# Decoder layer on one core: the normalised tokens of the context stage transposed by DMA instead of by TensorE

## The chip, the cores and the metric

The kernel runs on one core of one Trainium2 chip. The metric is the device time of one execution in microseconds (us); less is better. The engines are named as the profile names them: PE (TensorE), DVE (VectorE), ACT (ScalarE), POOL (GpSimd) and SP (the engine that issues all DMAs of this kernel).

## What is computed

A pre-norm decoder layer over 4 x 1024 tokens of 1024 values, f32 in and out: causal attention, then a product of the normalised tokens with a matrix per batch (both rounded to an fp8 grid), then a mixture-of-experts layer with one shared expert matrix, 16 routing weights and a top-k choice of tokens for each expert. The part that the change touches is the second half:

```python
x = x + attention(layernorm(x))                                # 32 tiles of 128 tokens
x = x + (fp8(layernorm(x)) @ fp8(ctx)) + mask                  # "context product", one ctx per batch
xf = layernorm(x)                                              # x3 in the kernel
S = softmax(xf @ router_w + router_b)                          # 16 experts
G, idx = top_k(S.T, 256)                                       # tokens of each expert
y = zeros.at[idx].add(G[..., None] * (xf[idx] @ expert_w + expert_b))
x = x + y
```

Since all experts share one matrix, the kernel computes z = xf @ expert_w once for each token and multiplies it by the sum of the token's gates. Products that need f32 accuracy are made of f16 parts: high and low part of each operand, three matmuls for one product.

## The kernel before

The program is written out by engine: five blocks, each a list in a fixed order, with semaphores between them. After attention come three stages.

**Context stage.** A loop over slots `s` of one token tile each (32 tiles, `NT`). Tile g goes through the slots as a pipeline. ACT scales the tile (`scale_tokens`, L1194), DVE rounds it (`magic`, `round_tokens`, L1670 to L1681), SP transposes it by DMA into `xqT` (L634), PE multiplies it (`ctx_product`, L924), DVE adds the result to the tile (`residual2`, L1690) and takes its moments (`moments2`, L1696, L1699), ACT takes the root (`deviation2`, L1198), DVE makes the factors (`norm_factors2`, L1705 to L1709), ACT writes the normalised tile `x3` in f32 (`normalise2`, L1204). PE then transposes x3 by eight 128x128 products with the identity into two PSUM banks (`x3_transposes`, L932), ACT copies them to the high f16 part of `x3T` (`x3T_high`, L1211, two instructions) and DVE subtracts to get the low part (`x3T_low`, L1715, two instructions). `router(g)` (L942) and the expert products read x3T.

**Expert products.** 32 tiles of 16 steps; a step is three matmuls (L960 to L962). `EARLY` = 7 steps are done in each slot from slot `FIRST_E` = 4 on, split around `ctx_product` and `router`; ACT moves each finished half of z to `z_sb` (`evacuate_z`, L1220). `x3T` and `z_sb` share one ring of `SLOTS` = 28 places; the z of the first `SPILL` = 5 tiles go to DRAM (`spill`, L627).

**Top-k and the end.** When the last router is done, DVE and PE run a softmax and a search of 30 rounds for the thresholds. PE has the rest of the expert products in its list: 8 steps before the softmax's transposes (L983), 4 in each round, the rest after the gates. Then, tile by tile in `final_order`, POOL adds the expert bias to z (L1887), DVE multiplies by the gate and adds (L1812), SP stores the tile. The spilled tiles come back through one buffer `zl` (L665): the load of the next waits for the output of the one before it, and they stand at every third place of `final_order`.

SP's list in the context stage is, for each tile: load of the tile four further on (`turn`, L541), store of x2 (L617), transpose of xq (L634), now and then a mask row (L548), once the 2 MB of batch 3's matrix (`load_batch`, L544), and a spill.

Of the kernel before, what the change touches and what calls it, by code (L numbers as in the profile page):

```python
# [27 lines left out]
P = 128  # L28
# [34 lines left out]
UNITS = NARROW * PAIRS + (QT - NARROW) * HEADS  # L63
SLOTS = 28
SPILL = 5
STEPS = 16
EARLY = 7
FIRST_E = 4


def decoder_layer(nc, x, ctx_w, mask, wq, bq, wk, bk, wv, bv, wo, router_w, router_b, expert_w, expert_b, out):
# [9 lines left out]
    with ExitStack() as ctx:  # L81
# [93 lines left out]
        w_e = at("w_e", [P, 2, DT, D], F16, R0)  # L175
        x3T = at("x3T", [P, SLOTS, 2, DT, P], F16, R0 + 32 * KB)
        z_sb = at("z_sb", [P, SLOTS, D], F32, R0 + 32 * KB)
        w_st = at("w_st", [P, 4, D], F32, R0 + 88 * KB)
# [151 lines left out]
        x2_stored = [sem(f"x2_stored{j}") for j in range(4)]  # L330
        x3T_done = sem("x3T_done")
        x3T_hi = sem("x3T_hi")
        x3T_lo = sem("x3T_lo")
        router_done = sem("router_done")
# [123 lines left out]
        assert len(mag_n) == NT + DT  # L458
        final_order = [5, 6, 0, 7, 8, 1, 9, 10, 2, 11, 12, 3, 13, 14, 4] + list(range(15, NT))
        from_dram = [g for g in final_order if g < NT - 4]  # L460
# [12 lines left out]
        def _(sp):  # L473
# [155 lines left out]
            def transpose_xq(g):  # L629
# [4 lines left out]
                sp.dma_start(xqT[g % 2][:], xq[:], transpose=True).then_inc(xqT_loaded, 16)  # L634

            for g in range(2):
                transpose_xq(g)
# [3 lines left out]
            for g in range(NT - 4):  # L641
                turn(g, g % 4, g // 4 + 1)
                store_x2(g + 1, (g + 1) % 4)
                transpose_xq(g + 3)
                if g % QT == QT - 3:
                    sp.wait_ge(x1b_ready, g + 3)
                    load_mask(g // QT + 1)
                if g == 2 * QT - 1:
                    sp.wait_ge(y_done, 2 * QT)
                    load_batch(3)  # L650
                if spilled < SPILL and z_slot_of(spilled) <= g + 2:
                    spill(spilled)
                    spilled += 1
# [12 lines left out]

            transpose_xq(NT - 1)
            sp.wait_ge(y_done, NT)
            sp.wait_ge(x1b_ready, NT)
# [3 lines left out]
            for n in range(4):  # L673
                load_x2l(n)
            sp.wait_ge(x3T_done, 2 * NT)
            sp.wait_ge(z_spilled, SPILL * 16)
# [18 lines left out]
        def _(pe):  # L695
# [231 lines left out]

            def x3_transposes(g):
                pe.wait_ge(x3_ready, g + 1)
                for c in range(2):  # L930
                    for d in range(4):
                        last = nc.tensor.transpose(ps[:, X3_BANK + c, d * P:(d + 1) * P],  # L932
                                                   x3[:, (4 * c + d) * P:(4 * c + d + 1) * P], id_f[:])
                    last.then_inc(x3T_done, 1)

            def router(g):
                pe.wait_ge(x3T_lo, 2 * g + 2)
# [10 lines left out]
            def expert_steps(count):  # L948

                for n in range(step[0], min(step[0] + count, NT * STEPS)):  # L950
                    g, half, d = n // STEPS, n % STEPS // DT, n % DT
                    if d == 0:
                        if half == 0:
                            pe.wait_ge(x3T_lo, 2 * g + 2)
# [12 lines left out]
            pe.wait_ge(we_lo, DT)  # L967
            for s in range(NT + 3):
                if 2 <= s < NT + 2:
                    x3_transposes(s - 2)  # L970
                if s >= FIRST_E:
                    expert_steps(EARLY // 2)
                if s < NT:
                    ctx_product(s)
                if s >= 3:
                    router(s - 3)
                if s >= FIRST_E:
# [28 lines left out]
        def _(act):  # L1006
# [193 lines left out]
            def normalise2(g):  # L1200
                act.wait_ge(x2_ln, g + 1)
                if g == 0:
                    act.wait_ge(x1_stored[1], NT // 2 * 16)
                A(x3[:], x1l[:, g % 4, :], ACT.Identity, scale=rs[:], bias=nb[:]).then_inc(x3_ready, 1)  # L1204

            def x3T_high(g):
                if g >= SLOTS - 1:
                    act.wait_ge(z_spilled, (g - SLOTS + 2) * 16)
                for c in range(2):
                    act.wait_ge(x3T_done, 2 * g + c + 1)  # L1210
                    A(x3T[:, x3_slot(g), 0, 4 * c:4 * c + 4, :].rearrange("p t q -> p (t q)"), ps[:, X3_BANK + c, :], ACT.Copy)\  # L1211
                        .then_inc(x3T_hi, 1)

# [10 lines left out]
            scale_tokens(0)  # L1224
            for s in range(NT + 3):
                if s + 1 < NT:
# [5 lines left out]
                if 2 <= s < NT + 2:  # L1232
                    x3T_high(s - 2)
                if 1 <= s < NT + 1:
                    deviation2(s - 1)

            steps = (NT + 3 - FIRST_E) * EARLY + 8
            act.wait_ge(soft_sum, 1)
# [8 lines left out]
        def _(dve):  # L1247
# [462 lines left out]

            def x3T_low(g):
                for c in range(2):
                    dve.wait_ge(x3T_hi, 2 * g + c + 1)
                    own = lambda hl: x3T[:, x3_slot(g), hl, 4 * c:4 * c + 4, :].rearrange("p t q -> p (t q)")
                    V.tensor_tensor(own(1), ps[:, X3_BANK + c, :], own(0), ALU.subtract).then_inc(x3T_lo, 1)  # L1715

# [7 lines left out]
            round_tokens(0)  # L1724
            for s in range(NT + 4):
                if s >= 4:
                    logits(s - 4)
                if s + 1 < NT:
# [7 lines left out]
                if 2 <= s < NT + 2:  # L1736
                    x3T_low(s - 2)
                if 1 <= s < NT + 1:
# [17 lines left out]
            V.tensor_tensor(lg[:], lg[:], per_expert(lmx[:]), ALU.subtract).then_inc(soft_sum, 1)  # L1756
            dve.wait_ge(x3T_done, 2 * NT)
            V.tensor_reduce(of_e[:], id_f[:].rearrange("p (j e) -> p e j", e=E), AX_X, ALU.add)
# [156 lines left out]
```

## Time and profile before

| | us |
|---|---|
| median of 3 runs (2235.6 to 2236.24) | 2236.01 |
| the profiled execution | 2233.02 |
| its span, first to last instruction | 2231.2 |
| busy over the span: PE, DVE, ACT, POOL | 2068.7, 1824.7, 1322.6, 422.4 |

The last three lines belong to one execution, the first to others. Busy times are means over stages with different limits; the context stage lies at about 1703 to 2003 us of the span, the top-k rounds at 2028 to 2110, the outputs from 2123 to the end.

### The profile page before, as it was taken

To read this page: it belongs to the slowest core of one execution; us is meant where nothing else is said; L and a number is where in the kernel's file an instruction comes from. 1 tells how busy PE (TensorE), PEld (TensorE's weight loads), DVE (VectorE), ACT (ScalarE), POOL (GpSimd) and SP (SyncE) were. 2 spreads that over 40 slices of the span, in tenths; PEclk is the share of its full clock that TensorE was granted. 3 is DMA by queue.
4 is the path that set the end of the run, shared out by engine and by line. 5 is a ranking of instruction groups with operands and counts; after the bars stand their busy time and mean duration, and the time that the engine had idled before them with its cause. 6 is when DMAs were issued, how large, how long until landed. Compare 5 with 4: busy or idle time off the path is not lost.

```text
span 2231.2 us, 45986 instructions
## 1 busy us (share of the span) xinstructions
PE 2068.7 (93%) x18402; PEld 1276.5 (57%) x18402; DVE 1824.7 (82%) x3572; ACT 1322.6 (59%) x2866; POOL 422.4 (19%) x313
## 2 busy tenths in 40 slices
PE   4989999998999999889999999999995999999997
PEld 3545566665556666646666664666662455555543
DVE  7658989987788888778888866779997999994569
ACT  5456667766677777666777756677883444442111
POOL 0000000002323221133223112323130000002059
PEclk8989999999999999999999999999998999999999
DMA  7024443323432322224322212324315456530087
GB/s 294 1 71 109 114 109 89 91 74 71 116 81 63 86 55 61 77 62 119 82 63 77 62 49 62 81 67 153 87 44 172 146 181 200 152 112 35 1 294 272
DMA packets 212807, 230.68 MB, mean 103 GB/s; under 512 B 162032, under 2 KB 162160, under 8 KB 212592
## 3 DMA queue, kind: packets, MB, share of 16 engines
q1 hardware_dynamic: 212592, 227.73, 35.4%
q8 instruction: 145, 2.38, 0.4%
q14 instruction: 70, 0.57, 0.1%
HBM read 130.17 MB, written 59.77 MB: 85 GB/s over the span
## 4 chain that ended last, share of the span: by engine, by line
PE 43%; DVE 31%; ACT 9%; issue 7%; DMA 2%; SPq 1%; POOL 0%; DVEq 0%; ACTq 0%
DVE pT L1459 5%; PE ps L795 4%; DVE unread L1443 3%; PE ps L731 3%; PE ps L733 3%; PE ps L732 3%; PE ps L960 3%; PE ps L961 2%; PE ps L962 2%; PE ps L760 2%; PE ps L763 2%; PE ps L924 2%; ACT prob L1070 2%; DVE x2l L1812 2%; PE ps L828 2%
## 5 line engine op out<-in xcount | busy, mean ns | idle before, releaser
L1070 ACT ACTIVATE prob<-ps,ebias,sc 128x512 f32<-128x512 f32 (+7 forms) x512 | 424.9, 835 | 126.9 <-DVE unread L1443 104.1
L1459 DVE SCALAR_TENSOR_TENSOR pT<-ps,pT 128x384 f16<-128x384 f32 (+2 forms) x640 | 351.5, 591 | 72.0 <-ACT pT L1084 70.6
L1084 ACT ACTIVATE pT<-ps 128x384 f16<-128x384 f32 (+2 forms) x640 | 300.9, 525 | 84.6 <-PE ps L795 81.7
L1443 DVE TENSOR_SCALAR_CACHE_REDUCE unread<-ps,sc 128x640 fp8e4<-128x640 f32 (+3 forms) x256 | 275.0, 1074 | 53.9 <-PE ps L763 52.6
L760 PE MATMUL ps<-k_sb,q_sb 128*128 128x512 f16 (+3 forms) x768 | 251.2, 329 | 18.8 <-DVE k_sb L1393 8.6
L795 PE MATMUL ps<-id_f,prob 128*128 128x128 f32 x1664 | 234.6, 277 | 26.0 <-DVE pT L1459 24.7
L763 PE MATMUL ps<-k_sb,q_sb 128*128 128x512 f16 (+3 forms) x768 | 247.7, 328 | 0.0
L803 PE MATMUL ps<-v_sb,pT 128*128 128x64 f16 x2304 | 242.3, 193 | 5.7 <-ACT o_sb L1092 4.6
L804 PE MATMUL ps<-v_sb,pT 128*128 128x64 f16 x2304 | 242.5, 193 | 0.0
L805 PE MATMUL ps<-v_sb,pT 128*128 128x64 f16 x2304 | 242.5, 193 | 0.0
L803 PEld LDWEIGHTS ps<-v_sb,pT 128*128 128x128 f16 x2304 | 209.5, 98 | 51.1 <-ACT o_sb L1092 8.9
L804 PEld LDWEIGHTS ps<-v_sb,pT 128*128 128x128 f16 x2304 | 205.6, 98 | 40.9
L731 PE MATMUL ps<-xT,wT 128*128 128x512 f16 x576 | 222.3, 386 | 4.4 <-DVE wT L1331 3.8
L732 PE MATMUL ps<-xT,wT 128*128 128x512 f16 x576 | 221.8, 385 | 0.0
L733 PE MATMUL ps<-xT,wT 128*128 128x512 f16 x576 | 221.4, 384 | 0.0
L1092 ACT ACTIVATE o_sb<-ps,rinv 128x64 f32<-128x64 f32 x512 | 132.9, 314 | 143.7 <-PE ps L805 125.0
L795 PEld LDWEIGHTS ps<-id_f,prob 128*128 128x128 f32 x1664 | 185.0, 141 | 55.4 <-DVE pT L1459 41.8
L805 PEld LDWEIGHTS ps<-v_sb,pT 128*128 128x128 f16 x2304 | 205.9, 98 | 0.0
L828 PE MATMUL ps<-woT,oT 128*128 128x512 f16 x512 | 194.9, 381 | 6.4 <-ACT qt L1041 2.5
L829 PE MATMUL ps<-woT,oT 128*128 128x512 f16 x512 | 194.8, 380 | 0.0
L830 PE MATMUL ps<-woT,oT 128*128 128x512 f16 x512 | 194.7, 380 | 0.0
L962 PE MATMUL ps<-w_e,x3T 128*128 128x512 f16 x512 | 194.0, 379 | 0.0
(237 smaller groups left out, 4327.9 us busy)
## 6 DMA issues: line engine op xcount, KB each, us to landing
cx<-in_ctx_dram SPq DMA_DIRECT2D x64, 512.0 KB, 4.4
x<-in_x_dram SPq DMA_DIRECT2D x32, 512.0 KB, 3.7
x_dram<-x SPq DMA_DIRECT2D x32, 512.0 KB, 3.3
x1l<-x_dram SPq DMA_DIRECT2D x32, 512.0 KB, 3.3
x_dram<-x1l SPq DMA_DIRECT2D x29, 512.0 KB, 2.6
x2l<-x_dram SPq DMA_DIRECT2D x28, 512.0 KB, 5.3
out_dram<-x2l SPq DMA_DIRECT2D x28, 512.0 KB, 3.9
xa<-in_x_dram SPq DMA_DIRECT2D x24, 512.0 KB, 4.4
```

What stands on the lines that cost most here:

```text
L731: mm(bank, wT[:, 0, d, cols], xT[:, 0, d, toks], start=(d == 0), stop=False)
L732: mm(bank, wT[:, 0, d, cols], xT[:, 1, d, toks], start=False, stop=False)
L760: mm(bank, q, k_sb[:, j, 0, c:c + n], start=True, stop=False)
L763: last = mm(bank, q, k_sb[:, j, 1, c:c + n], start=False, stop=True)
L795: last = nc.tensor.transpose(psT[:, blocks.start + n, :], prob[:, g % 2, k * P:(k + 1) * P], id_f[:])
L803: mm(o, own(0, t), v_sb[:, t, 0, vc], start=(t == 0), stop=False)
L804: mm(o, own(0, t), v_sb[:, t, 1, vc], start=False, stop=False)
L805: last = mm(o, own(1, t), v_sb[:, t, 0, vc], start=False, stop=(t == i))
L1070: A(prob[:, slot, 512 * j:512 * j + width], src, ACT.Exp, scale=col(CEXP), bias=ebias[:, slot, j:j + 1], accum_out=rsum[:, h:h + 1]).then_ ...
L1084: A(pT[:, slot, 0, keys, :], psT[:, blocks, :], ACT.Copy, scale=P_SCALE).then_inc(pT_hi, 1)
L1443: V.tensor_scalar(unread[:, 0:(i + 1) * P], flat(src)[:, 0:(i + 1) * P], col(NEXP), LIMIT, ALU.mult, ALU.min, accum_out=ebias[:, slot, 0:1 ...
L1459: V.scalar_tensor_tensor(out=pT[:, slot, 1, keys, :], in0=psT[:, blocks, :], scalar=P_SCALE, in1=pT[:, slot, 0, keys, :], op0=ALU.mult, op ...
```

## The change

PE no longer transposes x3. ACT copies x3 to the high f16 half of a new row buffer `x3hl` (128 x 2048), DVE subtracts into its low half, and SP transposes the whole of it by one DMA of 128x16x128 into x3T. x3 and x3hl are single buffers, so ACT now waits for the low part of the tile before (`x3_lo`) before it writes x3, and for the transpose of the tile before (`x3T_loaded`) before it writes x3hl. The router of a tile runs one slot later, the loop has one slot more (`NT + 4`), expert steps start in slot 5 and are eight a slot; the ring has 27 places and six z go to DRAM.

```diff
-SLOTS = 28
-SPILL = 5
+SLOTS = 27
+SPILL = 6
-EARLY = 7
-FIRST_E = 4
+EARLY = 8
+FIRST_E = 5
-        final_order = [5, 6, 0, 7, 8, 1, 9, 10, 2, 11, 12, 3, 13, 14, 4] + list(range(15, NT))
+        final_order = [6, 7, 0, 8, 9, 1, 10, 11, 2, 12, 13, 3, 14, 15, 4, 16, 17, 5] + list(range(18, NT))
+            def transpose_x3(g):
+                sp.wait_ge(x3_lo, g + 1)
+                if g >= SLOTS - 1:
+                    sp.wait_ge(z_spilled, (g - SLOTS + 2) * 16)
+                sp.dma_start(x3T[:, x3_slot(g), :, :, :].rearrange("p h t q -> p (h t) q"),
+                             x3hl[:].rearrange("p h d -> p (h d)"), transpose=True).then_inc(x3T_loaded, 16)
                 transpose_xq(g + 3)
+                transpose_x3(g)
...
-            for s in range(NT + 3):
-                if 2 <= s < NT + 2:
-                    x3_transposes(s - 2)
+            for s in range(NT + 4):
                 if s >= FIRST_E:
                     expert_steps(EARLY // 2)
                 if s < NT:
                     ctx_product(s)
-                if s >= 3:
-                    router(s - 3)
+                if s >= 4:
+                    router(s - 4)
                 if s >= FIRST_E:
                     expert_steps(EARLY - EARLY // 2)
...
+                else:
+                    act.wait_ge(x3_lo, g)
                 A(x3[:], x1l[:, g % 4, :], ACT.Identity, scale=rs[:], bias=nb[:]).then_inc(x3_ready, 1)
+            def x3_high(g):
+                act.wait_ge(x3_ready, g + 1)
+                if g:
+                    act.wait_ge(x3T_loaded, 16 * g)
+                A(x3hl[:, 0, :], x3[:], ACT.Copy).then_inc(x3_hi, 1)
...
+            def x3_low(g):
+                dve.wait_ge(x3_hi, g + 1)
+                V.tensor_tensor(x3hl[:, 1, :], x3[:], x3hl[:, 0, :], ALU.subtract).then_inc(x3_lo, 1)
```

SP's list around the load of batch 3's matrix (`wq_3`), before: x1l is the load of a later token tile, `x_dram<-x1l` the store of x2.

```order
341 L541 DMA x1l<-x_dram 128x1024
342 L617 DMA x_dram<-x1l 128x1024
343 L634 DMA_TRANSPOSE xqT_129<-xq 128x8x128
344 L544 DMA wq_3_125<-wq_dram 128x8x1024
345 L541 DMA x1l<-x_dram 128x1024
346 L617 DMA x_dram<-x1l 128x1024
```

And now, at the same place of the program:

```order
356 L542 DMA x1l<-x_dram 128x1024
357 L618 DMA x_dram<-x1l 128x1024
358 L635 DMA_TRANSPOSE xqT_130<-xq 128x8x128
359 L642 DMA_TRANSPOSE x3T<-x3hl 128x16x128
360 L545 DMA wq_3_126<-wq_dram 128x8x1024
361 L628 DMA z_dram<-z_sb 128x1024
362 L542 DMA x1l<-x_dram 128x1024
363 L618 DMA x_dram<-x1l 128x1024
```

The transpose of x3 stands ahead of the matrix, and the sixth spill has come to stand between the matrix and the next token tile.

ACT's list in one slot of the steady part, before (`rq` is the scaled tile, `x_131` is x3, `sd` the root):

```order
1549 L1194 ACTIVATE rq<-x1l,nbx,rsx 128x1024
1550 L1204 ACTIVATE x_131<-x1l,nb,rs 128x1024
1551 L1220 ACTIVATE z_sb<-ps,sc 128x512
1552 L1211 ACTIVATE x3T<-ps 128x512 x2
1553 L1198 ACTIVATE sd<-mv,eps 128x1
```

And now (`x_132` is x3):

```order
1561 L1195 ACTIVATE rq<-x1l,nbx,rsx 128x1024
1562 L1207 ACTIVATE x_132<-x1l,nb,rs 128x1024
1563 L1221 ACTIVATE z_sb<-ps,sc 128x512
1564 L1213 ACTIVATE x3hl<-x_132 128x1024
1565 L1199 ACTIVATE sd<-mv,eps 128x1
```

The copies from PSUM are replaced, in the same place, by one copy of x3 to the row buffer; the root of the next tile stands behind it.

## Rows read from the trace of the kernel before

**Rows 1.** Busy time by engine (with instruction counts) in two slots, PE clock, DMA share, GB/s

```profile
1903.93:1922.45 18.52, 18.52 (x125) 9.84 (x123) 18.18 (x32) 8.66 (x12) 0.00 (x0) 1.00 0.46 142
```

**Rows 2.** Timeline of DVE in one slot: start, duration, engine, line, operation

```profile
1861.04 1.23 DVE L1715 TENSOR_TENSOR x3T<-ps,x3T 128x512 f16<-128x512 f32 x2
1862.19 0.15 DVE L1705 RECIPROCAL rs<-sd 128x1 f32<-128x1 f32 x1
...
1862.70 1.21 DVE L1685 TENSOR_TENSOR x1l<-x1l,mask_b 128x1024 f32<-128x1024 f32 x1
1863.83 0.18 DVE L1719 TENSOR_REDUCE lg<-ps 128x16 f32<-128x32 f32 x1
...
1865.26 1.28 DVE L1690 SCALAR_TENSOR_TENSOR x1l<-ps,sc,x1l 128x1024 f32<-128x1024 f32 x1
...
1870.29 1.24 DVE L1715 TENSOR_TENSOR x3T<-ps,x3T 128x512 f16<-128x512 f32 x2
```

**Rows 3.** Timeline of PE in the same slot

```profile
1861.74 0.55 PE L942 MATMUL ps<-rw,x3T 128*128 128x32 f16 x16
1862.14 0.38 PE L960 MATMUL ps<-w_e,x3T 128*128 128x512 f16 x1
...
1864.73 1.04 PE L932 MATMUL ps<-id_f,x 128*128 128x128 f32 x8
1865.61 0.38 PE L960 MATMUL ps<-w_e,x3T 128*128 128x512 f16 x1
...
1867.55 3.62 PE L924 MATMUL ps<-wq,xqT 128*128 128x512 bf16 x16
...
1871.00 0.55 PE L942 MATMUL ps<-rw,x3T 128*128 128x32 f16 x16
```

**Rows 4.** Source view of L1384: durations of one instruction in ns, min/median/max

```profile
L1384 DVE SCALAR_TENSOR_TENSOR xhl<-xa,xhl x24: 1215/1217/3404, 153.9 to 1309.1; 128x1024 f16<-128x1024 f32 x24
```

**Rows 5.** Source view of L634, transposes of 128x1024: issue time, then time to landing

```profile
L634 SPq DMA_TRANSPOSE xqT<-xq x32: 1232/1238/1557, 1709.6 to 1990.8; - x32
...
DMA to landing us min/median/max: 3.0/3.1/6.8
```

**Rows 6.** Source view of L514, transposes of 128x512: time to landing

```profile
DMA to landing us min/median/max: 2.4/2.5/5.7
```

**Rows 7.** Windows around the first xq transpose, with no other DMA in flight

```profile
1710.00:1713.00 3.00, 0.10 (x1) 0.13 (x2) 2.06 (x3) 0.83 (x1) 0.00 (x0) 0.50 0.46 87
```

**Rows 8.** Groups by line: busy us, mean ns of one, idle before

```profile
L1211 ACT ACTIVATE x3T<-ps 128x512 f16<-128x512 f32 x64 | 34.8, 594 | 29.1 <-PE ps L932 29.1
```

**Rows 9.** Timeline of ACT in the same slot, its idle time before in brackets

```profile
1870.40 0.29 ACT L1198 ACTIVATE sd<-mv,eps 128x1 f32<-128x1 f32 x1 [3.95 <-DVE mv L1699]
```

**Rows 10.** Timeline around the load of batch 3's matrix

```profile
1870.25 0.57 SPq L544 DMA_DIRECT2D wq<-wq_dram  x1
...
1873.33 0.32 SPq L541 DMA_DIRECT2D x1l<-x_dram  x1
...
1882.77 1.24 ACT L1194 ACTIVATE rq<-x1l,nbx,rsx 128x1024 f32<-128x1024 f32 x1 [2.83 <-DMA x1l<-x_dram]
...
1884.04 0.69 DVE L1670 TENSOR_SCALAR rq<-rq 128x1024 int32<-128x1024 int32 x1 [1.53 <-ACT rq L1194]
```

**Rows 11.** Timeline at the end of the context stage

```profile
1987.07 1.28 DVE L1690 SCALAR_TENSOR_TENSOR x1l<-ps,sc,x1l 128x1024 f32<-128x1024 f32 x1
...
2027.35 0.60 PE L983 MATMUL ps<-id_f,pr 128*128 128x128 f32 x4
```

**Rows 12.** Timeline of POOL from the gates to the end

```profile
2134.47 2.35 POOL L1887 TENSOR_TENSOR zl<-zl,eb_b 128x1024 f32<-128x1024 f32 x1 [111.37 <-DMA zl<-z_dram]
...
2168.47 2.34 POOL L1887 TENSOR_TENSOR zl<-zl,eb_b 128x1024 f32<-128x1024 f32 x1 [2.42 <-DMA zl<-z_dram]
2170.77 54.96 POOL L1887 TENSOR_TENSOR z_sb<-z_sb,eb_b 128x1024 f32<-128x1024 f32 x17
```

**Rows 13.** Source view of L962, last matmul of a step: first and last start

```profile
L962 PE MATMUL ps<-w_e,x3T x512: 377/379/379, 1745.3 to 2219.3; 128*128 128x512 f16 x171
```

More of the change, by code:

```diff
@@ L175, in decoder_layer @@
         w_e = at("w_e", [P, 2, DT, D], F16, R0)
-        x3T = at("x3T", [P, SLOTS, 2, DT, P], F16, R0 + 32 * KB)
-        z_sb = at("z_sb", [P, SLOTS, D], F32, R0 + 32 * KB)
+        x3hl = at("x3hl", [P, 2, D], F16, R0 + 32 * KB)
+        x3T = at("x3T", [P, SLOTS, 2, DT, P], F16, R0 + 36 * KB)
+        z_sb = at("z_sb", [P, SLOTS, D], F32, R0 + 36 * KB)
         w_st = at("w_st", [P, 4, D], F32, R0 + 88 * KB)
@@ L330, in decoder_layer @@
         x2_stored = [sem(f"x2_stored{j}") for j in range(4)]
-        x3T_done = sem("x3T_done")
-        x3T_hi = sem("x3T_hi")
-        x3T_lo = sem("x3T_lo")
+        x3_hi = sem("x3_hi")
+        x3_lo = sem("x3_lo")
+        x3T_loaded = sem("x3T_loaded")
         router_done = sem("router_done")
@@ L667, in _ @@
             transpose_xq(NT - 1)
+            for g in range(NT - 4, NT):
+                transpose_x3(g)
             sp.wait_ge(y_done, NT)
@@ L674, in _ @@
                 load_x2l(n)
-            sp.wait_ge(x3T_done, 2 * NT)
             sp.wait_ge(z_spilled, SPILL * 16)
@@ L926, in ctx_product @@
                 last.then_inc(y_done, 1)
[L928 to L934, printed above, removed]
             def router(g):
-                pe.wait_ge(x3T_lo, 2 * g + 2)
+                pe.wait_ge(x3T_loaded, 16 * g + 16)
                 if g:
@@ L953, in expert_steps @@
                         if half == 0:
-                            pe.wait_ge(x3T_lo, 2 * g + 2)
+                            pe.wait_ge(x3T_loaded, 16 * g + 16)
                         if g:
@@ L1203, in normalise2 @@
                     act.wait_ge(x1_stored[1], NT // 2 * 16)
+                else:
+                    act.wait_ge(x3_lo, g)
                 A(x3[:], x1l[:, g % 4, :], ACT.Identity, scale=rs[:], bias=nb[:]).then_inc(x3_ready, 1)
[L1206 to L1212, printed above, removed]
+            def x3_high(g):
[3 more added lines that the diff above has]
+                A(x3hl[:, 0, :], x3[:], ACT.Copy).then_inc(x3_hi, 1)
             halves = [0]
@@ L1224, in _ @@
             scale_tokens(0)
-            for s in range(NT + 3):
+            for s in range(NT + 4):
                 if s + 1 < NT:
@@ L1232, in _ @@
                 if 2 <= s < NT + 2:
-                    x3T_high(s - 2)
+                    x3_high(s - 2)
                 if 1 <= s < NT + 1:
                     deviation2(s - 1)
-            steps = (NT + 3 - FIRST_E) * EARLY + 8
+            steps = (NT + 4 - FIRST_E) * EARLY + 8
             act.wait_ge(soft_sum, 1)
@@ L1709, in norm_factors2 @@
                 V.tensor_scalar(nb[:], mv[:, 0:1], rs[:], -1.0, ALU.mult, ALU.mult).then_inc(x2_ln, 1)
[L1711 to L1715, printed above, removed]
+            def x3_low(g):
+                dve.wait_ge(x3_hi, g + 1)
+                V.tensor_tensor(x3hl[:, 1, :], x3[:], x3hl[:, 0, :], ALU.subtract).then_inc(x3_lo, 1)
             def logits(g):
@@ L1724, in _ @@
             round_tokens(0)
-            for s in range(NT + 4):
-                if s >= 4:
-                    logits(s - 4)
+            for s in range(NT + 5):
+                if s >= 5:
+                    logits(s - 5)
                 if s + 1 < NT:
@@ L1736, in _ @@
                 if 2 <= s < NT + 2:
-                    x3T_low(s - 2)
+                    x3_low(s - 2)
                 if 1 <= s < NT + 1:
@@ L1756, in _ @@
             V.tensor_tensor(lg[:], lg[:], per_expert(lmx[:]), ALU.subtract).then_inc(soft_sum, 1)
-            dve.wait_ge(x3T_done, 2 * NT)
+            dve.wait_ge(x3_lo, NT)
             V.tensor_reduce(of_e[:], id_f[:].rearrange("p (j e) -> p e j", e=E), AX_X, ALU.add)
```

## The prediction

> **What bounds it now.** I read the busy times by stage first, then one slot of the steady context stage on each engine, then the end. In the two slots of [rows 1] PE is busy for all of 18.52 us and DVE for 18.18 of them: the stage has two limits at almost the same height. The timelines show the same. DVE's list repeats after 1870.29 - 1861.04 = 9.25 us [rows 2], PE's after 1871.00 - 1861.74 = 9.26 us [rows 3], and neither row set has an idle time in brackets. So taking work from PE alone moves the stage only down to DVE's list, and the reader should look for what the change takes from DVE. From the end of the stage to the gates PE alone sets the pace, its list being full. From the gates on POOL does: the reader sees 17 adds in 54.96 us [rows 12], 3.23 us each, with no wait in between, and before that an add that waits for each reload of a spilled tile.
>
> **PE in a slot.** Pieces from [rows 3]: router 1862.14 - 1861.74 = 0.40; four steps 1864.73 - 1862.14 = 2.59, so 0.6475 a step; the eight transposes 1865.61 - 1864.73 = 0.88; context product 1871.00 - 1867.55 = 3.45. Before: 0.40 + 7 x 0.6475 + 0.88 + 3.45 = 9.26. After: 0.40 + 8 x 0.6475 + 3.45 = 9.03. PE is then 0.2 us shorter than DVE and no longer the limit.
>
> **DVE in a slot.** Two subtractions of 512 from PSUM become one of 1024 from SBUF. The pair holds DVE from 1861.04 until the next instruction starts at 1862.19, 1.15 us [rows 2]. The new one has the shape of L1384, 1.217 us [rows 4]; an SBUF instruction of 1.21 us holds DVE for 1863.83 - 1862.70 = 1.13 us [rows 2]. I take 0.02 us a slot. The slots that PE paced (some 12, after the matrix load) gain 0.01 more. Over about 30 slots this is **-0.7 us**.
>
> The trace puts the pair at 1.15 us. The Trainium skill (Perfetto Trace Analysis, Optimizing Scalar/DVE Operations) gives a cost per instruction of about 125 ns on PSUM and 60 ns on SBUF; an estimate by it is 1.32 us for the pair and 1.13 for the single one, 0.19 us a slot and some 6 us in all, and the sum below would be about +3 instead of +8.4. The row does not show it, and I go by the row.
>
> **ACT and the new transposes.** Two copies of 0.594 us [rows 8] become one of about 1.2; nothing moves by that, as ACT idles 3.95 us in a slot before its root [rows 9]. What is new is the wait of x3_high for the transpose of the tile before. The DMA of 128x2048 is not in the trace. Landing takes 2.5 us for 512 columns [rows 6] and 3.1 for 1024 [rows 5]: 0.6 for each 512, so 4.3 us for 2048. From the other side, two transposes of 1024 one behind the other are 1.24 (issue) + 1.24 + 3.1 = 5.6 us. I take 4.3, being the continuation of two sizes of the same instruction. Issue: 1.24 us; its work on the 16 DMA engines: 0.46 x 3.0 = 1.38 us for 1024 [rows 7], so 2.8 us a slot, which lifts the DMA share from 0.46 [rows 1] to 0.46 + 2.8/9.25 = 0.76. The queues stay open on average.
>
> In the times of the slot shown: the low part would be done at 1870.29 + 1.24 = 1871.53, the transpose lands at 1875.9 (1877.1 by the upper bound), x3_high must start by 1879.54 - 1.2 = 1878.3 so that DVE's next subtraction is not late. Slack 2.4 us (1.2). Queued behind x3_high on ACT is the root of the next tile, for which DVE's norm_factors2 waits, so beyond 6.8 us of landing every slot would grow. On SP the transpose is issued from 1871.53 to 1872.8, before the next token load at 1873.33 [rows 10]. No cost in an ordinary slot.
>
> **The load of batch 3's matrix.** Here the DMA queue is full already. Before, the matrix is issued at 1870.25, the next token load at 1873.33, and that lands 9.4 us later: ACT starts at 1882.77, DVE has idled 1.53 us [rows 10]. After, SP reaches the matrix only when the x3 transpose ahead of it is issued, at 1872.8, 2.55 us later, and the sixth spill stands between matrix and token load: 512 KB at 142 GB/s / 0.46 = 309 GB/s [rows 1] is 1.7 us. The token load lands up to 4.3 us later, and as the wait is already uncovered, all of it can reach DVE. Lower bound 0, if the queue drains as before. I take the side of the upper one: **+3.5 us**. Mask rows and the other spills stand behind the transpose too and push the token load by 1 to 3 us, but it is not waited for there.
>
> **The end of the stage.** One slot more, and eight steps instead of seven. Before, from the x2 of tile 29 (1987.07 + 1.28 = 1988.35) to the softmax transposes at 2027.35 it is 39.0 us [rows 11], with PE behind DVE. After, PE is ahead and starts tile 30's product at that moment. Its list then holds 2 products, 6 routers and 4 + 4 + 4 + 4 x 8 + 8 = 52 steps: 6.9 + 2.4 + 33.7 = 43.0 us. **+4.0 us**. The transpose of tile 31 lands some 6 us before its router. The top-k rounds keep four steps each, so they cost the same.
>
> **The outputs.** Reloads of spilled tiles start POOL's adds at 2134.47 and, three later, at 2168.47: 11.33 us for a round of three outputs [rows 12]. A sixth spill turns three outputs of 3.23 us, 9.70 together, into one more such round: **+1.6 us**. The 31 expert steps fewer that are left after the loop (20 us of PE) buy nothing here: PE's last step starts at 2219.3 [rows 13], while POOL works without a wait until 2170.77 + 54.96 = 2225.7.
>
> **Sum:** -0.7 + 3.5 + 4.0 + 1.6 = +8.4 us. On the profiled execution's 2233.0 that is 2241.4; the runs shown have their median 3 us above that execution, 2236.0, so I predict **2244.4 us**. A difference of 0.2%, 4.5 us, is about what a measurement can tell from none here.
>
> **Rivals.**
> - *Late transposes.* Landing takes more than 6.8 us in each slot, since the new DMA shares the queues with token load, store and xq transpose; L634 shows single landings of 6.8 [rows 5]. Then ACT's wait paces the stage: at 7.5 us 0.7 us a slot, 30 slots, +21, so 2265; at 8.7 us (twice 4.3) +57. Against it: medians of 2.5 and 3.1 in the same stage and in attention. 13%.
> - *DVE gains more.* An instruction of 1024 from PSUM takes 1.28 us, from SBUF 1.21 [rows 2]; if each of the pair pays this 0.07 and the new one doesn't, a slot loses 0.12 us more, 3.6 over 30: 2240.8. It shows as a DVE list of about 9.1 us. With a cheap matrix load it ends within 0.2%. 17%. The rule of the Trainium skill named above (Perfetto Trace Analysis, Optimizing Scalar/DVE Operations) would make this gain larger still.
> - *Faster: the products set the end.* If the outputs waited for z, 31 steps moved into slots would take 20 us from the end: 2244.4 - 20 = 2224. For it: PE ends only some 6 us before POOL. Against: POOL's list has no wait for z. It decides if POOL idles for ACT's z_sb. 10%.
> - The sum as above: 60%, with a range of its own of 2240 to 2250.
>
> **How the numbers follow.** Slower by over 0.2% (above 2240.5): nearly all of the main case, the late transposes, and half of the second rival: 0.74. Within 0.2%: the other half, and a main case whose matrix load costs nothing (8.4 - 3.5 = +4.9, at the edge): 0.16. Faster: 0.10. The range for 8 in 10 is 2238 to 2260: it takes in the main case with its unknown costs at both bounds, the second rival, and half of the first.
>
> **What would show it.** Right: DVE's list repeats after 9.2 us in a slot with no wait at x3_low; PE has small gaps; x3T lands 4 to 5 us after issue; a DVE idle of 4 to 6 us once, at the matrix load; 43 us from tile 29's x2 to the softmax transposes; five reloads of some 11 us, then 14 adds of 3.2. Wrong: ACT waiting for the DMA of x3T in each slot; slots clearly under 9.2; POOL waiting for z, or outputs that run faster once PE is done earlier.

## The result, and the profile of the changed kernel

The changed kernel takes 2250.94 us (median of 4 runs, 2247.79 to 2255.12), the kernel before 2235.81 (4 runs, 2234.74 to 2236.24): the ratio is 1.0068, with a 95% interval of 1.0055 to 1.008. It is slower by 15.1 us. The prediction was 2244.4 within 2238 to 2260, so sign and range hold, and the forecast was 6.5 us short. The main case's own range, 2240 to 2250, was just left.

The profiled execution of the changed kernel takes 2249.36 us, 16.3 more than that of before. Three of these lie ahead of the change: tile 0's x2 begins at 1721.25 us against 1718.22, after attention that nobody touched. Over all kernels run here that instant scatters between 1716.6 and 1723.3; the mean clock granted up to it lies between 0.974 and 0.978 and does not follow it (0.977 at both ends). So I cut every execution at the same four events and count from tile 0's x2: the start of tile 29's x2, of the softmax's transposes, of the gate products, and the end.

| us | before | after | difference | predicted |
|---|---|---|---|---|
| tile 0's x2 to tile 29's (the slots) | 268.85 | 272.17 | +3.3 | -0.7 + 3.5 |
| to the softmax's transposes (end of the stage) | 40.28 | 48.17 | +7.9 | +4.0 |
| to the gate products (search rounds) | 94.84 | 94.89 | 0 | 0 |
| to the end (outputs) | 109.01 | 111.12 | +2.1 | +1.6 |
| sum | 512.98 | 526.35 | +13.4 | +8.4 |

**The steady slot.** The first fence is the window view of two slots after, against [rows 1]; columns as there.

```profile
1904.00:1922.36 18.36, 18.36 (x115) 8.79 (x114) 18.02 (x28) 8.85 (x11) 0.00 (x0) 1.00 0.78 201
```

Two slots take 18.36 us where they took 18.5, and the DMA share is 0.78 where it was 0.46. The next rows are PE's timeline in a slot shortly after the matrix load; they answer to [rows 3].

```profile
1904.21 3.62 PE L935 MATMUL ps<-wq,xqT 128*128 128x512 bf16 x16
...
1913.24 2.97 PE L935 MATMUL ps<-wq,xqT 128*128 128x512 bf16 x13
```

PE's list now repeats after 9.03 us, while PE catches up after the matrix. DVE's takes 9.18, as the next rows show: rows picked from the timeline after, from the last mask slot to the matrix load. They answer to [rows 2, 9, 10].

```profile
1857.95 0.88 SPq L549 DMA_DIRECT2D mask_b<-in_mask_Bx1xS_ff_dram  x1
1858.84 1.28 DVE L1691 SCALAR_TENSOR_TENSOR x1l<-ps,sc,x1l 128x1024 f32<-128x1024 f32 x1
...
1859.40 0.38 SPq L542 DMA_DIRECT2D x1l<-x_dram  x1
...
1863.86 1.17 DVE L1714 TENSOR_TENSOR x3hl<-x,x3hl 128x1024 f16<-128x1024 f32 x1
1864.95 0.16 DVE L1706 RECIPROCAL rs<-sd 128x1 f32<-128x1 f32 x1
...
1867.34 0.69 DVE L1671 TENSOR_SCALAR rq<-rq 128x1024 int32<-128x1024 int32 x1 [0.56 <-ACT rq L1195]
1868.68 1.28 DVE L1691 SCALAR_TENSOR_TENSOR x1l<-ps,sc,x1l 128x1024 f32<-128x1024 f32 x1
1870.29 1.06 ACT L1213 ACTIVATE x3hl<-x 128x1024 f16<-128x1024 f32 x1 [1.27 <-DMA x3T<-x3hl]
1873.70 1.17 DVE L1714 TENSOR_TENSOR x3hl<-x,x3hl 128x1024 f16<-128x1024 f32 x1
1874.90 1.76 SPq L642 DMA_TRANSPOSE x3T<-x3hl  x1
1876.70 1.14 SPq L545 DMA_DIRECT2D wq<-wq_dram  x1
1877.86 1.28 DVE L1691 SCALAR_TENSOR_TENSOR x1l<-ps,sc,x1l 128x1024 f32<-128x1024 f32 x1
...
1878.63 0.38 SPq L542 DMA_DIRECT2D x1l<-x_dram  x1
...
1891.04 0.69 DVE L1671 TENSOR_SCALAR rq<-rq 128x1024 int32<-128x1024 int32 x1 [5.24 <-ACT rq L1195]
1892.38 1.28 DVE L1691 SCALAR_TENSOR_TENSOR x1l<-ps,sc,x1l 128x1024 f32<-128x1024 f32 x1
```

Read the x2 rows (L1691) first. 1868.68 to 1877.86 is an ordinary slot, 9.18 us. 1858.84 to 1868.68 is 9.84: the token load stands behind a mask row and a spill, ACT waits for it and DVE 0.56 us for ACT. 1877.86 to 1892.38 is 14.52: the matrix load, with 5.24 us of idle DVE. ACT does wait for the transpose of the tile before (1870.29, 1.27 us), but the copy is done at 1871.35 and DVE comes to it only at 1873.70, so this wait costs nothing. The source view of the new transposes gives issue and landing:

```profile
L642 SPq DMA_TRANSPOSE x3T<-x3hl x32: 1317/1920/4435, 1735.9 to 2020.3; - x32
...
DMA to landing us min/median/max: 4.2/4.3/6.5
```

**The end of the stage** holds what the prediction did not see. Rows picked from the timeline after, which answer to [rows 11].

```profile
1993.42 1.28 DVE L1691 SCALAR_TENSOR_TENSOR x1l<-ps,sc,x1l 128x1024 f32<-128x1024 f32 x1
...
1999.64 22.46 SPq L642 DMA_TRANSPOSE x3T<-x3hl  x4
2022.20 1.00 SPq L682 DMA_DIRECT2D eb_b<-in_L_ffn_expert_b_dram  x1
...
2027.46 4.66 POOL L1886 TENSOR_TENSOR z_sb<-z_sb,eb_b 128x1024 f32<-128x1024 f32 x2 [321.56 <-DMA eb_b<-in_L_ffn_expert_b_dram]
2030.46 2.20 DVE L1752 SCALAR_TENSOR_TENSOR lg<-lg,sc,rb_b 128x512 f32<-128x512 f32 x1
2033.80 2.53 POOL L1886 TENSOR_TENSOR zl<-zl,eb_b 128x1024 f32<-128x1024 f32 x1 [1.68 <-DMA zl<-z_dram]
2034.63 1.80 DVE L1759 COPY same_e<-of_e 128x128 f32<-128x128 f32 x1
2036.30 4.68 POOL L1886 TENSOR_TENSOR z_sb<-z_sb,eb_b 128x1024 f32<-128x1024 f32 x2
2036.46 2.33 DVE L1760 SCALAR_TENSOR_TENSOR before_e<-future,same_e 128x128 f32<-128x128 f16 x1
2039.12 0.69 DVE L1765 TENSOR_REDUCE sd<-pr 128x32 f32<-128x512 f32 x1
2040.23 1.30 DVE L1767 TENSOR_TENSOR pr<-pr,sd 128x512 f32<-128x512 f32 x1
2041.59 0.66 PE L984 MATMUL ps<-id_f,pr 128*128 128x128 f32 x4 [3.61 <-DVE pr L1767]
```

And the bias load and the same small instructions in the kernel before:

```profile
2002.83 0.34 SPq L670 DMA_DIRECT2D eb_b<-in_L_ffn_expert_b_dram  x1
...
2024.16 0.23 DVE L1760 COPY same_e<-of_e 128x128 f32<-128x128 f32 x1
2024.42 0.29 DVE L1761 SCALAR_TENSOR_TENSOR before_e<-future,same_e 128x128 f32<-128x128 f16 x1
...
2026.16 0.69 DVE L1768 TENSOR_TENSOR pr<-pr,sd 128x512 f32<-128x512 f32 x1
```

PE's list is longer, as predicted: 48.17 - 3.61 = 44.56 against 40.28, which is +4.3. On top of it PE now waits 3.61 us for the softmax. SP issues the last four x3 transposes ahead of the load of the expert bias, which therefore goes out at 2022.20 instead of 2002.83. POOL's five adds of the bias start when it lands, and they now run beside the softmax on DVE, whose small instructions on SBUF become many times longer: the copy 1.80 us instead of 0.23, L1760 2.33 instead of 0.29. In the kernel before one instruction of the softmax met an add in this way (L1756, 2.01 us, where the same instruction takes 0.69 after), and PE did not wait for it.

**The outputs**, POOL's timeline after, answer to [rows 12].

```profile
2148.45 2.35 POOL L1886 TENSOR_TENSOR zl<-zl,eb_b 128x1024 f32<-128x1024 f32 x1 [107.47 <-DMA zl<-z_dram]
...
2194.73 2.34 POOL L1886 TENSOR_TENSOR zl<-zl,eb_b 128x1024 f32<-128x1024 f32 x1 [2.63 <-DMA zl<-z_dram]
2197.03 45.02 POOL L1886 TENSOR_TENSOR z_sb<-z_sb,eb_b 128x1024 f32<-128x1024 f32 x14
```

Five reloads start adds here (a sixth came ahead of the search), a round takes (2194.73 - 2148.45) / 4 = 11.57 us, then come 14 adds of 3.22 without a wait. POOL sets the end as before, but not alone: an add by itself takes 2.35 us and DVE's gate product (L1811) 1.28, while here they take 3.32 and 3.36 at the median, and the pair repeats after 3.29. So the two engines take turns on these tiles, before and after the change; this is read from the durations, as no run gives the adds to another engine.

### The profile page after: what moved, and what is told of

It reads as the page before. It is cut to its first block, busy times and chain, and to the rows that moved or that the text cites. A ratio compares the mean times of both kernels' runs of the same rounds, so it can differ in the third digit from the quotient of the medians.

```text
span 2247.6 us, 45506 instructions
## 1 busy us (share of the span) xinstructions
PE 2047.3 (91%) x18146; PEld 1246.6 (55%) x18146; DVE 1823.9 (81%) x3540; ACT 1321.9 (59%) x2834; POOL 419.6 (19%) x313
## 3 DMA queue, kind: packets, MB, share of 16 engines
q8 instruction: 143, 2.34, 0.4%
## 4 chain that ended last, share of the span: by engine, by line
PE 42%; DVE 29%; ACT 9%; issue 7%; DMA 4%; SPq 1%; POOL 1%; DVEq 0%; ACTq 0%; POOLq 0%
DVE pT L1460 5%; PE ps L806 4%; DVE unread L1444 3%; PE ps L742 3%; PE ps L744 3%; PE ps L743 3%; PE ps L963 3%; PE ps L964 3%; PE ps L965 3%; PE ps L771 2%; PE ps L774 2%; PE ps L935 2%; ACT prob L1071 2%; PE ps L839 2%; PE ps L840 2%
```

## The experiments

My theory after the result: three costs of about equal size, on SP's queue (matrix and mask slots), in PE's list at the end, and in the late bias; and nothing bought by the eighth step, since POOL sets the end. The rivals: the transposes themselves load the DMA queues so that every slot suffers; the sixth spill, not the transposes, makes the load of the matrix late; the changed kernel would win if only its tail were repaired. Each ratio is against runs of the kernel before made beside that run, whose medians lie between 2233.84 and 2235.16. Times "from x2" are those of the table, of the profiled execution.

**Bias ahead of the last two transposes.** SP issues bias, four x2 tiles and the first spilled z between the transposes of tiles 29 and 30.

```diff
-            for g in range(NT - 4, NT):
+            for g in range(NT - 4, NT - 2):
                 transpose_x3(g)
             sp.wait_ge(y_done, NT)
...
             load_zl(0)
+            for g in range(NT - 2, NT):
+                transpose_x3(g)
```

> The changed kernel with SP issuing the expert bias, the x2 tiles and the first spilled tile ahead of the last two x3 transposes instead of behind them. Theory 1 (moved load): SP's list made the bias wait for the last transpose (issued at 2022 us instead of 2003), so POOL's five adds fell on the softmax and slowed DVE, and PE waited 3.6 us for it. Then PE's wait ahead of the softmax transposes goes to under 0.5 us, DVE's long softmax instructions fall back to 0.3 to 0.9 us, and the kernel gains about 3.6 us. Rival (the chain is late anyway): the softmax is late because the last router runs one slot later; then PE still waits about 3 us and the time stays within 1 us.

Measured: 2249.43 us, ratio 1.0067 (1.0054 to 1.0079), about that of the changed kernel (1.0068). The wait before the softmax's transposes is gone, as the theory says, but the end of the stage still takes 46.60: the four x2 tiles (2 MB) now delay the transpose of tile 30, DVE's last subtraction waits 8.4 us for ACT's copy, which waits for the row buffer, and PE waits for the logits. The edit only moved the queueing.

**Only the small loads ahead.** The same, but with the x2 tiles behind the transposes.

```diff
             sp.dma_start(eb_b[:], row(expert_b).partition_broadcast(P)).then_inc(eb_loaded, 16)
-            for j in range(4):
-                sp.wait_ge(x2_stored[j], (NT // 4 - 1) * 16)
-            for n in range(4):
-                load_x2l(n)
             sp.wait_ge(z_spilled, SPILL * 16)
             load_zl(0)
+            for g in range(NT - 2, NT):
+                transpose_x3(g)
+            for j in range(4):
+                sp.wait_ge(x2_stored[j], (NT // 4 - 1) * 16)
+            for n in range(4):
+                load_x2l(n)
```

> The changed kernel with only the expert bias and the first spilled tile issued ahead of the last two x3 transposes; the four x2 tiles stay behind them. In the first form of this experiment PE's wait for the softmax went from 3.61 us to nothing, but the 2 MB of x2 delayed the x3 transposes and a router waited. Theory 1: without the x2 loads in front, the stretch from tile 29's x2 to the softmax transposes is 48.2 - 3.6 = 44.6 us. Rival (the DMA queue is the limit there whatever is loaded): it stays at 46 us or more.

Measured: 2244.52 us, ratio 1.0048 (1.0031 to 1.0064). Its timeline at the end of the stage:

```profile
2006.26 0.98 SPq L682 DMA_DIRECT2D eb_b<-in_L_ffn_expert_b_dram  x1
...
2010.83 5.35 POOL L1888 TENSOR_TENSOR z_sb<-z_sb,eb_b 128x1024 f32<-128x1024 f32 x2 [307.20 <-DMA eb_b<-in_L_ffn_expert_b_dram]
...
2031.41 0.23 DVE L1761 COPY same_e<-of_e 128x128 f32<-128x128 f32 x1
2031.68 0.29 DVE L1762 SCALAR_TENSOR_TENSOR before_e<-future,same_e 128x128 f32<-128x128 f16 x1
...
2036.06 0.60 PE L986 MATMUL ps<-id_f,pr 128*128 128x128 f32 x4
```

With POOL done before the softmax starts, the same instructions take 0.23 and 0.29 again, PE does not wait, and the end of the stage takes 44.40. So 44.4 is PE's list by itself (43.1 from the end of tile 29's x2; 43.0 was predicted), and the late bias costs the other 3.8. With its tail repaired the kernel is still 0.5% slower than the one before, so the last rival named above falls.

**The changed kernel again**, unchanged, beside these runs, to see how much its executions differ.

> The changed kernel as it is, on the chip of the runs beside it, as their base. Both theories: some 15 us over the kernel before, with the same three long slots, 3.6 us of PE waiting for the softmax, and about 526 us from the first x2 to the end; the part ahead of the first x2 may differ by a few us from one execution to the next.

Measured: 2253.3 us, ratio 1.0087 (1.0064 to 1.011). Slots and end of the stage repeat (272.05, 48.56), but the rounds take 97.38 instead of 94.89. This is where the 2.5 us are, in PE's timeline from the softmax's transposes on and then in the window view (columns as in [rows 1]):

```profile
2042.13 1.12 PE L984 MATMUL ps<-id_f,pr 128*128 128x128 f32 x4 [4.01 <-DVE pr L1767]
2043.04 0.63 PE L963 MATMUL ps<-w_e,x3T 128*128 128x512 f16 x1
2043.47 0.63 PE L964 MATMUL ps<-w_e,x3T 128*128 128x512 f16 x1
```

```profile
2042.10:2047.10 5.00, 4.96 (x14) 2.37 (x15) 0.98 (x4) 0.60 (x1) 0.00 (x0) 0.50 0.00 0
2047.30:2050.30 3.00, 3.00 (x17) 1.56 (x16) 1.36 (x6) 0.00 (x0) 0.00 (x0) 1.00 0.00 0
```

PE was idle for its 4.01 us, and the granted clock is 0.50 (1.2 GHz) for the next 5 us: matmuls follow each other after 0.43 us where they took 0.21. So the late bias is paid twice in this execution. It is not always so: of the six profiles in which PE idled 2.8 to 4.0 us here, three show the lower clock (this one, the run with the spill apart and the one with seven steps; their rounds take 97.38, 96.24, 96.57) and three do not (94.89 in the first). In the seven profiles without this wait, that of the kernel before among them, the rounds show no such loss (94.83 or 94.84, and 74.78 to 74.82 with three steps). This can account for a part of the changed kernel's wider scatter.

**Every spill one tile later**, meant to keep each of them off the place of a mask row or of the matrix.

```diff
-                if spilled < SPILL and z_slot_of(spilled) <= g + 2:
+                if spilled < SPILL and z_slot_of(spilled) <= g + 1:
```

> The changed kernel with each spill one tile later in SP's list, so that none shares a tile with a mask row or with batch 3's matrix. Theory 1 (spill ahead of the token load): the three slots that came out long (9.94, 9.84 and 14.52 us against 9.18) are long because a spill stands with a mask row or the matrix ahead of the token load. Then the two mask slots fall to 9.2 and the matrix slot by 1 to 2 us; 2 to 3.5 us in all. Rival (transpose work alone): the queues are late because of the x3 transposes themselves; then all three slots stay within 0.3 us.

Measured: 2246.76 us, ratio 1.0056 (1.0042 to 1.0069). The long slot goes from 14.52 to 14.03 us only:

```profile
1886.23 0.69 DVE L1671 TENSOR_SCALAR rq<-rq 128x1024 int32<-128x1024 int32 x1 [4.76 <-ACT rq L1195]
```

Of the two long mask slots the first becomes an ordinary one (9.94 to 9.18), the second stays (9.87). The half microsecond at the matrix is a net of two effects. The row that is needed for it is the x2 of the same tile in the kernel before:

```profile
1874.50 1.28 DVE L1690 SCALAR_TENSOR_TENSOR x1l<-ps,sc,x1l 128x1024 f32<-128x1024 f32 x1
```

Before, SP issues the matrix 4.25 us ahead of this x2 [rows 10]; after, 1.16 ahead (1876.70 against 1877.86): 3.1 us later. From the issue of the matrix to the rounding of the late tile (L1670, now L1671) it takes 13.79 us before, 14.34 after, and 12.86 in this run. So without the spill behind the matrix 1.5 us are saved. But the fifth spill has moved into the tile ahead of the matrix: from the issue of the x3 transpose there to that of the matrix it is 2.79 us instead of 1.80, and the matrix goes out only 0.17 ahead of x2, 1.0 later. The second rival is thus right for the smaller part: the larger one is the later issue, behind the x3 transpose. The second mask slot is the same case. The fifth spill has left the mask row's place, but the fourth has moved into the tile ahead of it: the x3 transpose between them takes 3.31 us to issue instead of 2.02, and the token load lands 7.24 us after x2, as before the edit (7.20). A mask row with no spill near it costs nothing: the third one has a slot of 9.19 in the changed kernel.

**The matrix in four pieces**, 512 KB behind each of four tiles.

```diff
-                if g == 2 * QT - 1:
-                    sp.wait_ge(y_done, 2 * QT)
-                    load_batch(3)
+                if 2 * QT - 1 <= g < 2 * QT + 3:
+                    k = 2 * (g - 2 * QT + 1)
+                    sp.wait_ge(y_done, 2 * QT)
+                    sp.dma_start(wq8[3][:, k:k + 2, :], wq_dram[3 * D + k * P:3 * D + (k + 2) * P, :]
+                                 .rearrange("(t p) n -> p t n", p=P)).then_inc(wq8_loaded[1], 16)
...
-                pe.wait_ge(wq8_loaded[b % 2], (b // 2 + 1) * 16)
+                pe.wait_ge(wq8_loaded[b % 2], 80 if b == 3 else (b // 2 + 1) * 16)
```

> The changed kernel with batch 3's matrix loaded in four pieces of 512 KB, one for each of four tiles, instead of 2 MB at once. Theory 1 (the queue is full only there): the long slot of 14.5 us falls to under 10, the next three may take 0.3 us more each: -4 to -5 us. Rival (the transposes and loads are slow to land for another reason, such as the matrix colliding with transposes whatever its size): the 5.3 us come back spread over the four slots.

Measured: 2245.81 us, ratio 1.0051 (1.0035 to 1.0068). The slots together take 269.01 instead of 272.17, as short as before; the long one is 10.77:

```profile
1886.26 0.69 DVE L1673 TENSOR_SCALAR rq<-rq 128x1024 int32<-128x1024 int32 x1 [1.48 <-ACT rq L1197]
```

The 2 MB in front of the token load are the cost, 3.75 us of the 5.3. I had expected the slot to fall below 10; the sixth spill and the first piece still stand ahead of one token load. The other three pieces, without a spill, have slots of 9.18 to 9.19.

**Seven steps a slot** in the changed kernel. The spills move with the products: the first now stands one tile behind the mask row.

```diff
-EARLY = 8
+EARLY = 7
```

> The changed kernel with seven expert steps a slot instead of eight, all else the same. Theory 1 (the products moved forward buy nothing, and those behind the last context product are on the path): the slots keep 9.18 us, since DVE sets them; the end of the stage loses five steps of 0.65, 3.2 us; PE ends some 17 us later after the gates but still ahead of POOL. About -3 us. Rival (PE work moved forward shortens the end): the outputs get slower when steps come back behind the gates; then the time goes up by 5 us or more.

Measured: 2246.68 us, ratio 1.0055 (1.0042 to 1.0067). The ordinary slot stays at 9.18, so the eighth step is free there and DVE is the limit. The slots together take 270.85, 1.3 less, because the two mask slots come out at 9.18 and 9.25; the first has lost its spill, while the second still has one. The end of the stage falls to 44.21, of which 2.78 is the wait: 41.43 of list against 44.56. The outputs take 110.0, not more than with eight. So the eighth step costs 3.1 us at the end of the stage and buys nothing later.

**Eight steps in the kernel before**, with PE's transposes.

```diff
-EARLY = 7
+EARLY = 8
```

> The kernel before with eight expert steps a slot and TensorE's transposes kept: one part of the change alone. Theory 1 (PE had no room): PE's slot of 9.26 us grows by one step, 0.65, to 9.9 in some 27 slots, and the end of the stage by 2 to 3 us: +18 to +20 us over the kernel before, nothing given back at the end. Rival (steps moved forward are given back behind the gates): within 5 us of the kernel before.

Measured: 2253.94 us, ratio 1.0084 (1.007 to 1.0098). Two routers in PE's timeline:

```profile
1903.37 0.55 PE L942 MATMUL ps<-rw,x3T 128*128 128x32 f16 x16
...
1913.27 0.56 PE L942 MATMUL ps<-rw,x3T 128*128 128x32 f16 x16
```

A slot takes 9.90 us, the sum of PE's pieces from [rows 3] (0.40 + 8 x 0.6475 + 0.88 + 3.45 = 9.91). So the DMA transposes do what the edit says: they make 0.88 us of room on PE. The outputs are no shorter (108.8) with the eighth step here either.

**Three steps in each search round, kernel before.** If PE's freed time is to count, PE has to be the limit somewhere. It is in the rounds: 2.73 us each with four steps.

```diff
-                expert_steps(4)
+                expert_steps(3)
                 pe.wait_ge(cnt_ready, n + 1)
```

> The kernel before with three expert steps in each top-k round instead of four, TensorE's transposes kept. Theory 1 (only the changed kernel has the room for it): the stretch up to the gates loses 20 us as in the changed kernel, but behind the gates PE then has 149 + 31 = 180 steps, 117 us, where POOL's outputs took 109 to the end; the end comes some 120 us behind the gates, so about 9 us of the 20 remain. Rival (the shorter rounds are worth the same in either kernel): 20 us less than the kernel before.

Measured: 2230.06 us, ratio 0.9981 (0.997 to 0.9992). The rounds take 74.78 us, 20 less, but the outputs 125.14, 16 more. POOL's timeline:

```profile
2197.37 2.35 POOL L1887 TENSOR_TENSOR z_sb<-z_sb,eb_b 128x1024 f32<-128x1024 f32 x1 [4.42 <-ACT z_sb L1220]
...
2218.09 2.34 POOL L1887 TENSOR_TENSOR z_sb<-z_sb,eb_b 128x1024 f32<-128x1024 f32 x1 [8.02 <-ACT z_sb L1220]
```

Here the products set the end: POOL waits for each of the last three z, and its adds and DVE's gate products then take 2.35 and 1.28 us, since they no longer meet. With seven steps a slot, most of what the rounds give up comes back after the gates.

**The same in the changed kernel.** Same edit.

```diff
-                expert_steps(4)
+                expert_steps(3)
                 pe.wait_ge(cnt_ready, n + 1)
```

> The changed kernel with three expert steps in each of the 31 top-k rounds instead of four, the others left for behind the gates. Theory 1 (the 20 us of PE work moved forward lie idle at the end): a round falls from 2.73 to about 2.1 us, 19 us less up to the gates; behind them PE has 118 + 31 = 149 steps, 96 us, which is less than POOL's outputs take, so nothing is given back: -19 us, some 4 us faster than the kernel before. Rival (the products come back at the end): the outputs get longer by 10 us or more, or the rounds are set by DVE at 2.5 us or more; a gain under 8 us.

Measured: 2230.8 us, ratio 0.9984 (0.997 to 0.9997). The rounds take 74.84 and the outputs only 112.6. POOL's last row, and the source view of a step's last matmul:

```profile
2176.02 45.08 POOL L1886 TENSOR_TENSOR z_sb<-z_sb,eb_b 128x1024 f32<-128x1024 f32 x14
```

```profile
L965 PE MATMUL ps<-w_e,x3T x512: 377/379/379, 1752.2 to 2211.1; 128*128 128x512 f16 x171
```

No wait for z: the last step starts at 2211.1, and POOL ends at 2221.1. The shorter rounds are worth 20 us in both kernels; what the 31 steps done early add is that the outputs take 112.6 instead of 125.1: 12.5 us of the 20 that the prediction's third rival gave them, for with the products out of the way POOL and DVE set the end again. Against the kernel before with the same rounds they just make up for what the change costs (2230.8 and 2230.06): 5.1 us in the slots and 7.5 at the end of the stage.

**All repairs together**: the small loads ahead, the spill apart, the matrix in four pieces, three steps a round. Nothing is new in it; the two shortest of the four edits again:

```diff
-                expert_steps(4)
+                expert_steps(3)
...
-                if spilled < SPILL and z_slot_of(spilled) <= g + 2:
+                if spilled < SPILL and z_slot_of(spilled) <= g + 1:
```

> The changed kernel with four edits together: expert bias and first spilled tile ahead of the last two x3 transposes, spills off the tiles with a mask row or the matrix, batch 3's matrix in four pieces, three steps a round. Theory 1: the terms add: 3 to 4 us at the softmax and up to 2.5 in the first rounds, 1 from the mask slots, 4 from the matrix, 20 from the rounds; 500 us or so from the first x2 to the end against 526 to 528, and about 2223 in time. Rival (they share one limit): less than 24 us below the changed kernel, because the outputs now wait for products or loads.

Measured: 2219.7 us, ratio 0.9938 (0.9924 to 0.9951). From x2 to the end 499.1 us, against 526.35 and 512.98. The kernel before with the same rounds takes 2230.06 (above), from x2 508.3. The run also shows what was left at the matrix: the slot of the first piece, now without a spill, takes 9.18, and the next, where the sixth spill stands beside the second piece, 10.24. It is piece and spill together that the token load waits for. The second mask slot, with a spill in the tile ahead as before, takes 10.17.

**And fewer steps in the last slots.** In the four slots after the last context product PE alone sets the pace; six steps there instead of eight.

```diff
+LATE = 6
...
+                count = EARLY if s < NT else LATE
                 if s >= FIRST_E:
-                    expert_steps(EARLY // 2)
+                    expert_steps(count // 2)
...
-                    expert_steps(EARLY - EARLY // 2)
+                    expert_steps(count - count // 2)
```

> The same with six instead of eight expert steps in each of the four slots behind the last context product. Theory 1: eight steps less on the path up to the softmax, 5.2 us, and behind the gates 157 steps or 102 us of PE, just under what POOL takes: 4 to 5 us less than with eight. Rival: the router of the last tile then waits for its transpose, or the outputs wait for the last products, and the gain is under 2 us.

Measured: 2218.4 us, ratio 0.9927 (0.9913 to 0.994). This is the lowest median, but only 1.3 us under that of the run before it, and the intervals overlap; the gain is seen in the profile. The end of the stage falls from 44.40 to 40.83, from tile 29's x2 to the softmax's transposes:

```profile
1988.90 1.28 DVE L1700 SCALAR_TENSOR_TENSOR x1l<-ps,sc,x1l 128x1024 f32<-128x1024 f32 x1
...
2029.73 0.60 PE L993 MATMUL ps<-id_f,pr 128*128 128x128 f32 x4
```

The 3.6 us are a little under the 4 to 5 expected: PE now waits 0.59 us for DVE ahead of one router and 0.69 for the transpose ahead of the last, as the rival said, though for less. The outputs (112.45) have grown by 0.2 only.

## Why the prediction was right, and where it was short

- **DVE sets the slot, PE has room.** Right. PE's list is 9.03 us, as worked out; DVE's fell from 9.245 to 9.18, 0.065 a slot where 0.02 to 0.03 were taken: about -1.8 us over 27 slots instead of -0.7. The new subtraction holds DVE for 1864.95 - 1863.86 = 1.09 us, the pair held it 1.15 [rows 2]. The second rival's 0.12 did not come. The Trainium skill (Perfetto Trace Analysis, Optimizing Scalar/DVE Operations) led to an estimate of 0.19 us a slot; the trace shows a third of it.
- **Landing of the new transposes.** Right: 4.3 us at the median, the continuation of 2.5 and 3.1 [rows 5, 6]. At most it is 6.5, under the 6.8 from which slots would have grown. The first rival falls with that, and with 26 slots of 9.18 and 9.19 or less. DMA share 0.78, predicted 0.76.
- **The matrix load.** Right: 14.52 - 9.18 = 5.34 us too much, before 10.88 - 9.245 = 1.63, so +3.7 where +3.5 was predicted. The two terms of its upper bound are there, the later issue with 3.1 us instead of 2.55, the spill with some 1.5 instead of 1.7. Less than their sum arrives because the matrix lands 10.5 us after its issue instead of 11.4; the 3.5 was chosen between bounds of 0 and 4.3, and it is in part luck that it fits so well.
- **Mask rows and spills, "it is not waited for there".** Wrong: two slots of 9.94 and 9.84 cost 1.4 us together. In the second, DVE idles 0.56 us for ACT, which waits for the token load. The delay of 1 to 3 us was foreseen, but it was not set against the slack: ACT takes the tile 5.3 us after x2 in an ordinary slot and 7.2 to 7.3 in these two, and in the run with seven steps 6.6 was already enough for a slot of 9.25.
- **"The end of the stage."** This is the step that failed. PE's list was right (43.0 predicted, 43.1 measured without the wait), but the step followed PE alone. On SP's list the four last x3 transposes stand ahead of the bias load, and each waits for its tile's subtraction; the bias goes out 19.4 us later (13.0 counted from tile 29's x2), POOL's adds fall on the softmax, and PE, which had been last there by 0.5 us only (DVE's L1768 ended at 2026.85, PE began at 2027.35 [rows 11]), waits 3.6 us. What stands behind the new transposes in SP's list was followed at the matrix load and not at this end of the list. Two runs with the bias ahead of the transposes remove the wait, and one of them the cost as well.
- **Rounds.** No cost was predicted, and the first profile has none. But in others PE's idle is followed by a lower granted clock, which adds 1.4 to 2.5 us.
- **Outputs.** Right in kind: one more reload round, +2.1 us where 1.6 was taken; a round takes 11.57 instead of 11.33. The adds that the prediction priced at 3.23 us each are POOL and DVE in turn, which it did not see.
- **The steps done early buy nothing at the end.** Right for this kernel: POOL never waits for z, and neither seven steps in the changed kernel nor eight in the one before change the outputs by more than 1.1 us. The third rival was the right mechanism for another kernel: with shorter rounds 12.5 of its 20 us are there.

The sign came from steps that held: the matrix, the longer list of PE, one more reload round. That the range held was in part luck: its upper part was kept for late transposes, which did not come, and was used by a wait for the softmax and by mask slots, both priced at nothing.

The terms as measured, -1.8 + 3.7 + 1.4 + 4.3 + 3.6 + 2.1 = +13.3, against +13.4 between the two profiles. The medians differ by 15.1. What is left of that is not traced; the two things seen to differ between executions are the length of the unchanged attention and the clock after the wait.

Open is why the second mask slot is nearly ordinary (9.25) in the run with seven steps, where its spill is still in place. Open is also how far the kernel before could go with the same care: of the repairs only the shorter rounds were tried in it, not the matrix in pieces, nor three steps in some of the rounds only.

## What to carry to other kernels

A DMA that is put into an issuing queue delays everything behind it until the semaphore that it waits for has come: go through the whole list of that queue, its end above all, and ask for each load behind it which engine it starts and beside whom that engine will then run. Time freed on one engine counts only where that engine is the last: here 0.88 us a slot on PE were worth nothing until the search rounds, where PE was the limit, were given fewer steps. With that alone the changed kernel drew level with the kernel before treated alike (0.9984 and 0.9981), and with the late loads repaired it came to 0.9938. And whoever costs the end of a stage by its longest list alone misses the engine that is second by half a microsecond.

## What the runs showed of the hardware

POOL's adds and some of DVE's instructions on SBUF excluded each other. In the changed kernel the copy starts at 2034.63 and ends at 2036.43, just after POOL's add that began at 2033.80 is over (2036.33); L1760 starts at 2036.46 and ends at 2038.79, just after the first of the two adds that began at 2036.30 (2.34 us each). A reduction of 128x512, L1765, beside the second one takes its usual 0.69. The Trainium skill (SBUF — State Buffer, section on SBUF's two separate sides) says that VectorE and GpSimd share a pair of ports as an exclusive lock: of a GpSimd instruction and a VectorE instruction that reads two inputs from SBUF or runs in a mode with two ports, whichever starts first holds it for the whole instruction, and the other blocks. The trace agrees: L1760 reads two inputs, and 0.29 became 2.33, while the reduction reads one and POOL's adds kept 2.33 to 2.53. The copy reads one input and went from 0.23 to 1.80; in which mode it ran the trace does not show.

The outputs show the same as a steady state: DVE's gate product reads two tiles from SBUF, and beside POOL's adds it takes 3.36 us instead of 1.28, the add 3.32 instead of 2.35.

The landing of a DMA transpose grew evenly with its size: 2.5, 3.1 and 4.3 us for 512, 1024 and 2048 columns of 128 partitions.

After 4.01 us without work TensorE was granted 0.50 of its clock (1.2 GHz) for some 5 us. An idle of 3.61 us was followed by the lower clock in one execution and not in another, and one of 2.78 us was followed by it as well.
